# Five normalizations moved into the blocks of the stages behind them, with borrowed buffers and banks

## The diff under test

`norm_stage`, a function with a block of its own, becomes a class `Norm` whose steps (`means`, `variances`, `square`, `roots`, `centre`, `scale`, `highs`, `lows`) are called in the engine streams of the stage behind it. Its buffers and banks are those of the stage. Weight splits of the first unit stand between the steps. The explicit table load is gone from three of the five norms; the count of fillers behind the second sum is 6, 12, 8, 6 and 8 where it was 12 each time (rms2 also has 4 ahead where it had 1), and 6 and 8 fillers are put at the ends of the attention and expert stages. The stages of memory and delta no longer clear their semaphores: the next stage does it. The loads and the final store have lost their own blocks.

```diff
 class Signals:
-    def __init__(self, nc):
-        self.nc, self.sems = nc, []
+    def __init__(self, nc, clears=True, kept=()):
+        self.nc, self.clears, self.sems = nc, clears, list(kept)
     def __exit__(self, *_):
-        self.nc.clear_and_free_semaphores(self.sems)
-        self.nc.all_engine_barrier()
+        if self.clears:
+            self.nc.clear_and_free_semaphores(self.sems)
+            self.nc.all_engine_barrier()
...
+    def variances(self, pe, fills):
+        nc, mean_mat = self.nc, self.K.mats[:, MEAN_C, :]
+        fill(nc, self.K, self.ps_fill[:], fills[0])
+        for t in range(self.NT):
+            pe.wait_ge(self.square_ready, t + 1)
+            for k in range(KC):
+                mm = nc.tensor.matmul(self.ps_var[t][:, 0:self.tile], mean_mat, self.squares[:, k, self.tok(t)], start=k == 0, stop=k == KC - 1)
+            mm.then_inc(self.var_ready, 1)
+            fill(nc, self.K, self.ps_fill[:], fills[1 + t])
...
# memory_stage, TensorE
+            pe.wait_ge(K.loaded, 48)
+            pe.wait_ge(K.spare_made, 1)
+            norm.means(pe)
+            norm.variances(pe, (1, 0, 6))
             pe.wait_ge(w_in[0], 16)
+            pe.wait_ge(*norm.finished)
...
# attention_stage
         def _(pe):
+            norm.means(pe)
+            norm.variances(pe, (1, 0, 12))
+            pe.wait_ge(norm.low_ready, norm.NT)
...
                 unit(u, first=u == 0, more=u + 1 < HEADS)
+            fill(nc, K, ps_s[0][:], 6)
...
         def _(act):
                 if first:
-                    split(u)
-                    split_v(u)
-                    split_v(u + 1)
-                    split(u + 1)
-                    split_out(u)
...
+            split(0)
+            split_v(0)
+            split_v(1)
+            norm.square(act)
+            split(1)
+            norm.roots(act)
+            norm.highs(act)
+            split_out(0)
...
# swiglu_stage
+        def _(sp):
+            sp.wait_ge(added, KC)
+            sp.dma_start(out_dram[:], X[:, :, tok]).then_inc(K.stored, 16)
+            sp.wait_ge(K.stored, 16)
         def _(pe):
+            norm.means(pe)
+            norm.variances(pe, (1, 0, 8))
+            pe.wait_ge(*norm.finished)
...
# experts_stage
+            norm.variances(pe, (4, 0, 8))
+            pe.wait_ge(*norm.finished)
             pe.wait_ge(K.router_in, 32)
...
             mm.then_inc(logits, 1)
+            pe.wait_ge(norm.low_ready, norm.NT)
...
                 close(j)
+            fill(nc, K, ps_g[0][:], 8)
...
+            norm.square(act)
             for j in range(UP_SLOTS):
                 split_up(j)
+            norm.roots(act)
+            norm.highs(act)
...
# delta_stage
         def _(pe):
+            ln.means(pe)
+            ln.variances(pe, (1, 0, 6))
             pe.wait_ge(W.inputs_in, 32)
+            pe.wait_ge(*ln.finished)
...
             mm.then_inc(f1_lin, 1)
+            pe.wait_ge(ln.low_ready, ln.NT)
...
-            for m in EARLY:
-                split(0, m)
+            nc.scalar.preload_act_table_set(LN_EXP)
+            split(0, D_Q)
+            split(0, D_K)
+            ln.square(act)
+            ln.roots(act)
+            split(0, D_V)
+            ln.highs(act)
+            split(0, D_F2)
...
         def _(dve):
             for buf in CLEAR:
                 nc.vector.memset(buf[:], 0.0).then_inc(cleared, 1)
+            ln.centre(dve)
...
-            for m in SPLIT_LOW_DVE.values():
-                split(0, m)
+            split(0, D_K)
+            ln.scale(dve)
+            ln.lows(dve)
+            split(0, D_V)
...
# program
-                norm_stage(nc, "ln0", K, X, XN, True, EPS5, loading=(others_in, 48))
-                memory_stage(nc, K, X, XN, memory_w, memory_in)
+                with Signals(nc, clears=False) as signals:
+                    memory_stage(nc, K, signals, X, XN, memory_w, memory_in, load)
+                    kept = signals.sems
...
-                norm_stage(nc, "ln1", K, X, HID, True, EPS5, parts=parts, then=(XN, EPS6, V_LN1))
...
-                attention_stage(nc, K, HID, XN, parts)
-                norm_stage(nc, "rms2", K, HID, XN, False, EPS6, V_LN2, parts=parts)
-                experts_stage(nc, K, X, XN, experts, HID, parts)
+                with Signals(nc, kept=kept) as signals:
+                    attention_stage(nc, K, signals, X, HID, XN, parts)
+                with Signals(nc) as signals:
+                    experts_stage(nc, K, signals, X, XN, experts, HID, parts)
...
-        norm_stage(nc, "ln2", K, X, XN, True, EPS5, mask_padding=True, parts=parts)
-        delta_stage(nc, K, X, XN, parts, W, dram)
-        norm_stage(nc, "ln3", K, X, XN, True, EPS5, first=HALF_T)
-        swiglu_stage(nc, "ffn", K, X, XN, ffn, HALF_T)
-        with nc.Block(no_gpsimd_drain=True) as block:
-            @block.sync
-            def _(sp):
-                sp.dma_start(out_dram[:], X[:, :, HALF_T:T]).then_inc(stored, 16)
-                sp.wait_ge(stored, 16)
+        with Signals(nc, clears=False) as signals:
+            delta_stage(nc, K, signals, X, XN, parts, W, dram)
+            kept = signals.sems
+        with Signals(nc, kept=kept) as signals:
+            swiglu_stage(nc, signals, "ffn", K, X, XN, ffn, HALF_T, out_dram)
```

More of the change, by code:

```diff
@@ L143, in fill, with __init__ @@
         nc.tensor.matmul(out, K.spare[:, 0:P], K.spare[:], start=True, stop=True)
-def norm_stage(nc, name, K, src, dst, centred, eps_col, weight_col=None, first=0, mask_padding=False, parts=None, then=None, fills=(1, 0, 12), loading=None):
+class Norm:
     NT = 2
[L153 to L158, removed]
+    def __init__(self, nc, K, signals, name, src, dst, centred, eps_col, buffers, banks, weight_col=None, first=0, mask_padding=False, parts=None, then=None):
+        NT = self.NT
+        self.nc, self.K, self.src, self.dst, self.centred, self.eps_col = nc, K, src, dst, centred, eps_col
+        self.weight_col, self.first, self.parts, self.then = weight_col, first, parts, then
+        self.tile = (T - first) // NT
+        self.squares, self.logvar, self.rstd, self.mean_sq = buffers
+        self.ps_mean, self.ps_var, self.ps_fill = banks[0:2], banks[2:4], banks[4]
@@ L160, in sem @@
         def sem(n):
             return signals(f"{name}_{n}")
[L163 to L169, removed]
@@ L170, in norm_stage @@
-        logvar_ready, rstd_ready, normed = (sem(n) for n in ("logvar", "rstd", "normed"))
-        high_ready, low_ready = sem("high"), sem("low")
+        self.mean_ready, self.centre_ready, self.square_ready, self.var_ready = (sem(n) for n in ("mean", "centre", "square", "var"))
+        self.logvar_ready, self.rstd_ready, self.normed = (sem(n) for n in ("logvar", "rstd", "normed"))
+        self.high_ready, self.low_ready = sem("high"), sem("low")
         if then is not None:
-            out, then_eps, then_weight = then
-            mean_sq = sb("mean_sq", [P, T])
-            mean_sq_step, logms_ready, rrms_ready, then_normed = (sem(n) for n in ("mean_sq_step", "logms", "rrms", "then_normed"))
-        else:
-            out, then_normed = dst, normed
@@ L178, in norm_stage @@
[L178 to L188, removed]
-        @block.sync
-        def _(sp):
-            if loading is not None:
-                sp.wait_ge(*loading)
@@ L195, in _ @@
[L195 to L205, removed]
-                for k in range(KC):
-                    mm = nc.tensor.matmul(ps_var[t][:, 0:TILE], mean_mat, squares[:, k, tok(t)], start=k == 0, stop=k == KC - 1)
-                mm.then_inc(var_ready, 1)
-                fill(nc, K, ps_fill[:], FILLS[1 + t])
@@ L211, in _ @@
[L211 to L264, removed]
@@ L267, in memory_stage @@
-def memory_stage(nc, K, X, XN, w, w_in):
+            self.out, self.then_eps, self.then_weight = then
+            self.mean_sq_step, self.logms_ready, self.rrms_ready, self.then_normed = (sem(n) for n in ("mean_sq_step", "logms", "rrms", "then_normed"))
+        else:
+            self.out, self.then_normed = dst, self.normed
+        self.body = dst if centred else src
+        self.steps = [1 if centred and not (mask_padding and t == 0) else KC for t in range(NT)]
+        self.NORMED = [sum(self.steps[:t + 1]) for t in range(NT)]
@@ new lines, in __init__, with tok, finished, means @@
+        self.LAST = self.NORMED if then is None else [KC * (t + 1) for t in range(NT)]
+    def tok(self, t):
+        return slice(self.first + t * self.tile, self.first + (t + 1) * self.tile)
+    @property
+    def finished(self):
+        return self.then_normed, self.LAST[-1]
+    def means(self, pe):
+        nc, mean_mat = self.nc, self.K.mats[:, MEAN_C, :]
+        for t in range(self.NT):
+            for k in range(KC):
+                mm = nc.tensor.matmul(self.ps_mean[t][:, 0:self.tile], mean_mat, self.src[:, k, self.tok(t)], start=k == 0, stop=k == KC - 1)
+            mm.then_inc(self.mean_ready, 1)
@@ new lines, in square, with roots @@
```

(95 more changed lines are left out.)

36 lines of the change are left out of this document (7 added, 29 removed).

## The computation

```python
def block(x):
    x = x + memory_attn(ln(x))          # ln0: conv, gates, associative scan
    h = ln(x)                           # ln1, and on top of it an RMS norm (ln1_w)
    hid = h + attention(rms(h, ln1_w))
    x = x + hid + experts(rms(hid, ln2_w))   # rms2; 16 experts, top 4, and a shared one
    x = x + delta_attention(ln(x))      # ln2; 16 heads, chunked delta rule
    return x + swiglu(ln(x))            # ln3; hidden width 1024

def ln(t):
    m, v = mean(t, -1), var(t, -1)
    return (t - m) / sqrt(v + 1e-5)
```

## Baseline

| what | us |
|---|---|
| time, median of 3 runs | 952.28 |
| the three times | 933.57, 952.28, 1002.77 |
| the profiled execution: span of the slowest core | 930.1 |
| spans of the eight cores | 926.8 to 930.1 |
| TensorE, share of the span | 850.2 (91%) |
| VectorE, ScalarE, GpSimd | 610.8, 571.5, 520.3 |

### Profiler output for the unedited kernel

The page is one execution under the profiler, slowest core; times in us unless marked ns, Lnnn a source line. Parts: engine busy times, 40 slices in busy tenths (PEclk is TensorE's granted clock), DMA queues, the critical chain, the costliest instruction groups (busy, mean ns, idle before and its releaser), DMA issues. The chain is left out here.

```text
span 930.1 us, 16245 instructions; the slowest of 8 cores (926.8 to 930.1 us)
## 1 busy us (share of the span) xinstructions
PE 850.2 (91%) x4920; PEld 686.7 (74%) x4920; DVE 610.8 (66%) x1292; ACT 571.5 (61%) x1275; POOL 520.3 (56%) x754
## 2 busy tenths in 40 slices
PE   7967999999979999867899999999999999989988
PEld 4435777777657788635788888888898888878766
DVE  4543555555535998567788787887978889756311
ACT  3955555555445666467676867768687685846332
POOL 0104444555314866124888787787877878787100
PEclk9998999999989999996999999999999999999999
DMA  6002453111014221061101001010010101000000
GB/s 193 34 1 75 166 193 134 46 46 47 1 45 91 72 71 55 1 188 56 52 23 54 1 24 64 25 64 1 25 64 24 64 1 36 1 12 2 1 1 12
DMA packets 20422, 48.07 MB, mean 52 GB/s; under 512 B 4688, under 2 KB 8272, under 8 KB 19440
## 3 DMA queue, kind: packets, MB, share of 16 engines
q1 hardware_dynamic: 20336, 47.02, 16.5%
HBM read 46.68 MB, written 0.33 MB: 51 GB/s over the span
## 5 line engine op out<-in xcount | busy, mean ns | idle before, releaser
L2061 POOL TENSOR_TENSOR dl_kq<-dl_kq,dl_dec 128x256 f32<-128x256 f32 x112 | 84.3, 753 | 56.3 <-PE dl_k L1517 56.3
L1517 PE MATMUL dl_k<-dl_kq,dl_ks 128*128 128x128 f32 (+1 forms) x896 | 110.2, 275 | 2.9 <-POOL dl_ks L2064 2.0
L1517 PEld LDWEIGHTS dl_k<-dl_kq,dl_ks 128*128 128x128 f32 x896 | 106.6, 191 | 5.4 <-issue 2.7
L1482 PE MATMUL dl_a<-XN_part,dl_w_part 128*128 128x512 f32 (+2 forms) x384 | 84.1, 357 | 8.1 <-DVE dl_yq L1867 5.1
L789 POOL TENSOR_TENSOR att_prob<-att_prob,att_inv 128x128 f32<-128x128 f32 (+1 forms) x64 | 45.5, 720 | 65.7 <-DVE att_inv L816 65.7
L2064 POOL TENSOR_TENSOR dl_ks<-dl_ks,dl_dec 128x256 f32<-128x256 f32 x112 | 80.7, 721 | 0.0
L1482 PEld LDWEIGHTS dl_a<-XN_part,dl_w_part 128*128 128x128 f32 x384 | 59.6, 193 | 19.2 <-DVE dl_yq L1867 7.1
L1769 ACT ACTIVATE dl_z<-dl_t 64x128 f32<-64x128 f32 x192 | 52.0, 271 | 33.2 <-PE dl_t L1543 29.1
L1946 DVE TENSOR_TENSOR dl_tm<-dl_tm,dl_t 128x256 f32<-128x256 f32 x112 | 46.6, 416 | 37.1 <-PE dl_t L1552 36.5
L1138 POOL TENSOR_TENSOR moe_up_part<-moe_up,moe_up_part 128x512 fp32r<-128x512 f32 x25 | 36.5, 1464 | 55.9 <-ACT moe_up_part L1082 55.9
L1543 PEld LDWEIGHTS dl_t<-dl_tm,dl_mt 128*128 128x128 f32 x384 | 48.2, 190 | 16.8 <-issue 7.2
(11 more groups left out here) (277 smaller groups left out, 2293.5 us busy)
## 6 DMA issues: line engine op xcount, KB each, us to landing
dw_proj<-in_delta_w SPq DMA_DIRECT2D x8, 1152.0 KB, 6.3
att_w<-in_attn_w SPq DMA_DIRECT2D x16, 512.0 KB, 3.8
moe_up<-in_ff_up SPq DMA_DIRECT2D x5, 1024.0 KB, 6.3
dl_beta<-beta_rows SPq DMA_DIRECT2D x16, 256.0 KB, 3.6
moe_down<-in_ff_down SPq DMA_DIRECT2D x5, 512.0 KB, 8.0
dw_out<-in_delta_w SPq DMA_DIRECT2D x8, 256.0 KB, 6.1
moe_share<-route_rows SPq DMA_DIRECT2D x8, 256.0 KB, 3.6
moe_up<-in_ff_up SPq DMA_DIRECT2D x1, 1280.0 KB, 7.0
```

The source lines that it names most:

```text
L1482: mm = nc.tensor.matmul(out[:, 0:width], w_parts[w][:, b, (KC * m + c) * P:(KC * m + c + 1) * P], rhs(x, c), start=n == 0, stop=n == len(p ...
L1517: mm = nc.tensor.matmul(bank_k[b][:, c * CH:c * CH + reads * HALF], ks[p][:, at], second, start=True, stop=True)
L2061: nc.gpsimd.tensor_tensor(halves_of(keys, 1), halves_of(keys, 1), bcast(d[:, :, 0], 2, half), ALU.mult).then_inc(b_kd.sem, 1)
```

## On the chip

Faster: a run takes 1.5% less time than it did.

The changed kernel takes 921.02 us (median of 4 runs, 918.45 to 921.41); the kernel before takes 933.57, 935.46, 952.28 and 1002.77 us. The ratio is 0.9849, with a 95% interval of 0.9831 to 0.9868: about 14 us faster, 1.5%. The span of the profiled execution went from 930.1 to 916.4 us.

What follows compares the result with a forecast made beforehand. The prediction took the seams as bound by waiting, with no overlap and each stage beginning on empty engines; savings of about 18 us off 933.57 left 916, said as 917 for splits ahead of ScalarE work, range 909 to 935 us.

Steps and rivals of the forecast that it cites:

- Everything lies at the seams, and the long stages keep their time: Whole kernel: the change acts only at the seams between stages, where nothing overlaps; the long bodies keep their order.
- Start, 1.9 us for the first matmul following the scaling directly: Norm ahead of the memory stage: the first matmul on its result directly follows the scaling, saving 1.9 us.
- Seam to attention, 2.6 us behind the norm: Between norm and attention: with weight splits done in the norm's waits TensorE starts at once, saving 2.6 us.
- Last seam, 2.4 us behind the norm: Norm ahead of the last stage: 8 fillers instead of 12 let the stage start near 902, saving 2.4 us.
- Seam to the experts, 4.5 us: RMS norm: 1.28 us table load gone, sums at full clock, expert matmuls near 271.5 instead of 275.95; about 4.5 us.
- such a loss: Splits standing ahead of squares or roots on ScalarE may lose some per cent of the gain: 917 instead of 916 us.
- Seam to delta, 5 us: Norm ahead of delta: 4.1 us of gap goes, faster sums add perhaps 1, less memsets before the centring; 5 us.
- faster sums: Norm ahead of the delta stage: its sums run faster and bring perhaps 1 us more.
- Heads, loads and store, 2 us: One meeting less at the heads of ln1 and ln3, an earlier load wait, store without its own block: some 2 us.
- The feared case: Three norms: logarithm and exponential reload tables in turn, 1.28 us each, and fillers hold the block ends: about 935 us.
- The clock: RMS norm and norm ahead of delta: sums at full clock behind new fillers, or faster by perhaps 1 us in the latter.

## Looking back

### Why the prediction was right in its direction and too large in its sum

The prediction took a sum of about 18 us off the lowest run of 933.57 us and said 917 us, 909 to 935; measured were 921.02 us and about 14 us. The main cause of the gain is that the engines meet less often. Two kinds of meetings were tested: those between a norm and its stage, and those with the semaphore clears behind the memory and delta stages. With each norm put back in a block of its own ahead of its stage, and the first weight splits behind it, the median span was 923.9 us, against 916.7 with only the splits put back there: 7.2 us. With the two clears put back alone the changed kernel took a median span of 919.8 instead of 915.05 us and a ratio of 0.9888 instead of 0.9849, some 4 us. With the first weight splits put back behind the norms, it was 1.6 us of span. With only the counts of fillers changed in the kernel before, the ratio was 0.9999. Over all runs and not the profiled ones alone the three steps are 6.8, 3.7 and 1.2 us of 13.4.

The next table has the part of this that lies between the norm's last scaling step and the stage's first matmul that needs the norm (medians over the cores, us; for the filler counts cores 4 to 7; the last column is the changed kernel):

| to the first matmul of | before | new filler counts only | norm in its own block, no clear behind it | one block |
|---|---|---|---|---|
| the memory stage | 1.95 | 0.85 | 0.54 | 0.15 |
| attention | 4.04 | 4.05 | 3.28 | 1.44 |
| the router | 2.23 | 2.22 | 1.93 | 0.05 |
| the small matmuls of delta | 2.23 | 2.22 | 1.93 | 0.15 |
| the last stage | 2.51 | 1.50 | 1.08 | 0.33 |

Three things show in it. Fewer fillers ahead of a meeting gave 1.1 us at the start and 1.0 us at the last norm. Each norm also had a clear and a second meeting of its own behind it, which went with its block: 0.3 to 0.4 us each (0.8 at attention, where a further block that only waited for a load went as well). And the meeting between norm and stage costs 0.4 us at the start and 0.75 us at the last norm, but 1.9 and 1.8 us ahead of the router and of delta's small matmuls, because there it also made them wait for the high and low parts of the norm's result (1.39 us), which they do not read. At attention the last step of the table also has the 0.8 us that the splits take there.

- *Everything lies at the seams, and the long stages keep their time.* Nearly so. The stages did not change by their code, but the granted clock in them did: the expert stage went from 107.20 to 108.81 us and the delta stage from 497.54 to 495.53.
- *Start, 1.9 us for the first matmul following the scaling directly.* Measured 2.33, of which 1.8 us are this wait (1.95 to 0.15 us). It was fillers more than the meeting: 1.1 us of it came with the new counts of fillers and 0.4 us with the meeting. The rest of the 2.33 is an earlier start of the norm, which also differs from run to run (its first matmul at 5.1 to 5.6 us in the changed kernel and its variants, 5.8 before).
- *Seam to attention, 2.6 us behind the norm.* Right: 3.20 us, of which 0.73 us is the shorter head (from the last residual add to the norm's first matmul, 1.13 to 0.39 us), counted under another term. The reason, splits done in the norm's waits, was the smaller part: splits put behind the norm again cost 0.66 us of it, and the meeting 1.05 us more.
- *Last seam, 2.4 us behind the norm.* Right in size: 3.12 us with 0.86 us of head in it. The fillers held TensorE and the meeting waited for them, as said, but the 4.08 us of the twelve fillers were read on a core at the lower clock (2.99 us on one at the full clock). With only the fillers changed this seam was 1 us shorter; the rest is the clear and the meeting.
- *Seam to the experts, 4.5 us.* Mis-sized: 3.02 us, of which 1.6 were given back in the expert stage. The largest part is that the router starts 0.05 us behind the scaling instead of 2.23. The sums ran at full clock, as forecast (1.89 us instead of 3.78), but not all of that was kept: with only the splits put behind the norm the way from the squares to the end of the scaling was 4.80 us instead of 6.34, and in the changed kernel it is 5.74, since the splits in the waits hold a scaling step back (1.50 us instead of 0.48). The prediction feared such a loss, on ScalarE, and allowed 1 us for all of it; it came on VectorE, beside a split on GpSimd. Of the 2.1 us between the router's first matmul and the experts' before, 1.8 are still there, because the router's sixteen matmuls are TensorE's own work. And the removed table load (1.28 us) brought nothing, since the squares begin 2.22 us behind the last add instead of 2.17. Taking away the 6 fillers at the end of attention gives 0.67 us back, and not piling the memory stage's semaphores on attention's clear 0.54 us: 2.17 - 1.28 + 0.67 + 0.54 is 2.10. The trace agrees with the Trainium skill on the load itself: "ScalarE: Activation LUTs", section "What ACT_TABLE_LOAD costs", puts it at about 1283 ns, and the rows have 1.28 us. The same section of the Trainium skill adds some 1380 ns of drain to every switch. The traces do not have it: a load in the delta stage begins 0.02 us behind the activation before it, takes 1.28 us, and the next activation starts 0.02 us behind it, so a switch cost 1.3 us here and not 2.66.
- *Seam to delta, 5 us.* This is the step that failed most: it is 1.04 us. "From 395.64 to 399.71 is 4.1 us" took for waiting what was mostly matmuls on the norm's result, the gate's and F1's. They take 3.23 us (396.48 to 399.71) in the kernel before and 3.23 us (386.95 to 390.18) in the one after; only 0.84 us there was the meeting. What was won lies ahead of them: they now start 0.15 instead of 2.23 us behind the scaling, 2.08 us. Against it stand 0.61 us of a longer head (0.97 to 1.57 us, by the 8 fillers at the end of the expert stage) and 0.43 us by which the memsets hold up the centring. The "faster sums" came from the one core that was read, core 7: there the mean sums took 3.58 us and the seam 14.26. Of the eight cores six had 12.65 us, with their sums at full clock already.
- *Heads, loads and store, 2 us.* The heads of ln1 and ln3 gave 1.6 us. The store, which goes out 0.03 instead of 0.77 us behind the last add, gave nothing: the end grew from 3.84 to 4.23 us, with a meeting and a longer clear now behind the store. With the two clears back in their own stages it was 3.66 us.
- *The feared case*, that logarithm and exponential would reload tables in turn, did not come: no load stands between them in any norm.
- *The clock* is in the sum for two norms only. The mean granted clock rose from 0.977 to 0.986; with only the counts of fillers changed it was 0.980, and the time was the same. Where TensorE paused 0.85 us at the last norm's head its sums ran at 2.4 GHz on all cores; with the two clears back it paused 1.77 us, six of eight fell to 1.2 GHz in the sums after, and the seam was 1.6 us longer on them. So a meeting can cost more than its own microsecond. It need not: the kernel before paused 1.71 us there and only two of eight cores fell, and what decides was not found. The Trainium skill, "TensorE: Matmul & The Clock Gate", section "HAM oscillation — how this bites in real kernels", tells of waits that throw TensorE back to half clock again and again. The trace agrees in kind only, at pauses of 1.8 and 2.3 us; the waits of which the Trainium skill tells there are for DMA, and longer. What is gained this way is not all kept: with the pause ahead of the router filled, the expert stage became 1.4 us shorter and the delta stage 2.8 us longer, by a stretch at the lower clock near 820 us on seven of eight cores. The gain of 2.0 us in the delta stage is of this kind: six of eight cores have such a stretch near 831 us in the kernel before (their delta stage takes 497.0 to 498.4 us, that of the other two 495.2), two near 823 us in the kernel after. Why it comes and goes stays open.

### What to carry to other kernels

Before a gap between a result and the first big use of it is booked as waiting, list what the engine does in it: 3.2 of the 4.1 us here were its own work. Read a seam on all cores and not only on the slowest: the slowest here had stretches at the lower clock in two seams (14.26 and 9.48 us) that six of the eight cores did not have (12.65 and 7.9 to 8.0). Ask of a meeting what it makes wait for work that nobody behind it reads yet: 1.39 us of 1.9 here. Merge small blocks and leave out clears between them before hiding small work in waits: the first brought some 7 and 4 us here, the second 0.66 us in one seam and 1.6 us of span at most. A clear that is deferred grows the next one (0.5 us), and fillers at the end of a block delay the meeting there (0.67 us).

### What the runs showed of the hardware that was not expected

Meetings with a semaphore clear and without one differ by 0.8 to 0.9 us of head (1.18 against 0.39 us, 1.31 against 0.39). A scaling step on VectorE took 1.50 us beside a weight split on GpSimd and 0.48 us without it. Here the lower clock moved rather than went: filling one pause of 1.0 us on TensorE took a stretch at 0.86 and 0.80 of full clock out of the expert stage, and one at 0.66 over 10 us came up in the delta stage 550 us later, so that a change of fillers has to be judged by the whole time and never by the stage that it helps.
